# Reciprocal softmax sums in layer 1's attentions: eight fp32 transposes replaced by one bf16 turn and eight products of 48 rows

## The diff under test

GpSimd splits the reciprocals in three bf16 parts whose sum is the fp32 value, side by side as 48 columns (`inverse_parts`). TensorE turns them with one bf16 product with the identity into PSUM bank 6 (`wide_send`), and VectorE copies the 48 x 128 result to SBUF as bf16 (`send`). Eight bf16 products over those 48 rows, with a constant of ones and zeros as weights (`head_rows`, written once by `wide_pool_marks`), then add the parts and spread each head over its 64 rows of the output (`wide_widen`). Where the step has chunks of projections, TensorE does the turn between the first and the second, and VectorE copies after the next maxima; where it has none, VectorE copies ahead of them.

```diff
--- before.py
+++ after.py
@@ -1248,7 +1248,14 @@
         turned_bufs = [arena[:, E1 * FF1 + 4 * N:E1 * FF1 + 8 * N], mA[:, 0:4 * N]]
         outs = arena[:, E1 * FF1:E1 * FF1 + 4 * N].rearrange("p (b c q) -> p b c q", b=2, c=8)
         v_rep = mA[:, 4 * N:6 * N].rearrange("p (j n) -> p j n", n=DH)
-        inverse_spread = probT[:, 0, :, :].rearrange("p c n -> p (c n)")
+
+        inverse_room = probT[:, 0, :, :].rearrange("p c n -> p (c n)")
+        INVERSE = 3 * H
+        head_rows = inverse_room[0:INVERSE, 0:HALF].bitcast(BF16).rearrange("p (c n) -> p c n", c=8)
+        inverse_turned = inverse_room[0:INVERSE, HALF:HALF + P // 2].bitcast(BF16)
+        inverse_parts = inverse_room[:, 5 * P:5 * P + INVERSE // 2].bitcast(BF16).rearrange("p (k h) -> p k h", k=3)
+        inverse_rest = inverse_room[:, 6 * P:6 * P + H]
+        head_marks = inverse_room[0:INVERSE, 7 * P:7 * P + H]
         wide_inverse = probT[:, 1, :, :].rearrange("p c n -> p (c n)")
 
         class Wide:
@@ -1271,6 +1278,7 @@
 
                 self.normed = counted("normed", "normed", 2 * WINDOWS)
                 self.projected, self.staged = (counted(x, x, 4 * B) for x in ("projected", "staged"))
+                self.sent, self.sent_sb = counted("sent", "gathered", WINDOWS), counted("sent_sb", "stored", WINDOWS)
 
             def keys(self, u):
                 return P if self.causal and u // 4 % 2 == 0 else S
@@ -1322,14 +1330,20 @@
                                             start=not A.causal, stop=True, skip_group_check=A.causal)
             last.then_inc(A.scored.sem, 1)
 
-        def wide_widen(pe, A, w):
+        def wide_send(pe, A, w):
+
             until(pe, A.spread, w + 1)
             if w:
                 until(pe, A.normed, 2 * w)
             else:
                 until(pe, A.staged, 8)
+            nc.tensor.matmul(ps[0:INVERSE, 6, 0:P], inverse_parts.rearrange("p k h -> p (k h)"), identb[:, :], start=True,
+                             stop=True).then_inc(A.sent.sem, 1)
+
+        def wide_widen(pe, A, w):
+            until(pe, A.sent_sb, w + 1)
             for c in range(8):
-                last = nc.tensor.transpose(ps[:, 6 + c // 4, tile(c % 4)], inverse_spread[:, tile(c)], ident[:, :])
+                last = nc.tensor.matmul(ps[:, 6 + c // 4, tile(c % 4)], head_rows[:, c, :], inverse_turned, start=True, stop=True)
             last.then_inc(A.widened.sem, 1)
 
         def wide_weigh(pe, A, w, part):
@@ -1370,9 +1384,15 @@
             for n in range(WIDE_UNITS + 7):
                 if n + 1 < WIDE_UNITS:
                     wide_score(pe, A, n + 1)
-                for c in chunks_at(n):
+                widening = n % 4 == 1 and 5 <= n < WIDE_UNITS + 5
+                chunks = chunks_at(n)
+                for c in chunks[0:1]:
                     wide_project(pe, A, c)
-                if n % 4 == 1 and 5 <= n < WIDE_UNITS + 5:
+                if widening:
+                    wide_send(pe, A, (n - 5) // 4)
+                for c in chunks[1:]:
+                    wide_project(pe, A, c)
+                if widening:
                     wide_widen(pe, A, (n - 5) // 4)
                 if n % 4 == 2 and n >= 10:
                     wide_out(pe, A, (n - 10) // 4)
@@ -1443,12 +1463,22 @@
                                             wide_inverse.rearrange("p (c i q) -> p i c q", c=8, q=BLOCK)[:, i:i + 2],
                                             ALU.mult).then_inc(A.normed.sem, 1)
 
+            def send(w):
+                until(v, A.sent, w + 1)
+                nc.vector.tensor_copy(inverse_turned, ps[0:INVERSE, 6, 0:P]).then_inc(A.sent_sb.sem, 1)
+
             maxima(0)
             for n in range(WIDE_UNITS + 7):
                 if n % 4 == 1 and n >= 9:
                     normalise((n - 9) // 4)
+
+                sending = n % 4 == 1 and 5 <= n < WIDE_UNITS + 5
+                if sending and not chunks_at(n):
+                    send((n - 5) // 4)
                 if n + 1 < WIDE_UNITS:
                     maxima(n + 1)
+                if sending and chunks_at(n):
+                    send((n - 5) // 4)
                 if n % 4 == 0 and 4 <= n < WIDE_UNITS + 4:
                     w = (n - 4) // 4
                     until(v, A.exped, 4 * w + 4)
@@ -1460,13 +1490,23 @@
                     until(v, A.outed, w + 1)
                     add(w)
 
+        def wide_pool_marks(pool):
+
+            pool_link(pool, nc.gpsimd.tensor_tensor(head_marks, ident[0:INVERSE, 0:H], ident[0:INVERSE, H:2 * H], ALU.add))
+            pool_link(pool, nc.gpsimd.tensor_tensor(head_marks, head_marks, ident[0:INVERSE, 2 * H:3 * H], ALU.add))
+            pool_link(pool, nc.gpsimd.tensor_copy(head_rows.rearrange("p c (t d) -> p (c t) d", t=2),
+                                                  head_marks.unsqueeze(2).broadcast_to([INVERSE, H, DH])))
+
         def wide_pool(pool, A):
             for w in range(WINDOWS):
                 until(pool, A.inverted, w + 1)
                 if w:
-                    until(pool, A.widened, w)
-                nc.gpsimd.tensor_copy(inverse_spread.rearrange("p (h d) -> p h d", h=H),
-                                      rsum[:, w % 4, :].unsqueeze(2).broadcast_to([P, H, DH])).then_inc(A.spread.sem, 1)
+                    until(pool, A.sent, w)
+                sums_ = rsum[:, w % 4, :]
+                pool_link(pool, nc.gpsimd.tensor_copy(inverse_parts[:, 0, :], sums_))
+                pool_link(pool, nc.gpsimd.tensor_tensor(inverse_rest, sums_, inverse_parts[:, 0, :], ALU.subtract))
+                pool_link(pool, nc.gpsimd.tensor_copy(inverse_parts[:, 1, :], inverse_rest))
+                nc.gpsimd.tensor_tensor(inverse_parts[:, 2, :], inverse_rest, inverse_parts[:, 1, :], ALU.subtract).then_inc(A.spread.sem, 1)
 
         def wide_sp(sp, A):
             sp.wait_ge(A.v_sems[1], 1)
@@ -2405,6 +2445,7 @@
             nc.gpsimd.tensor_copy(up2[:, :, :].rearrange("p e n -> p (e n)"), mA[:, 0:E2 * HID2]).then_inc(narrowed, 1)
             nc.gpsimd.tensor_copy(dn2[:, :, :, :].rearrange("p e c n -> p (e c n)"),
                                   mA[:, E2 * HID2:E2 * HID2 + E2 * 2 * D]).then_inc(narrowed, 1)
+            wide_pool_marks(pool)
             wide_pool(pool, A1a)
             wide_pool(pool, A1b)
             l3_attn_pool(pool)
```

## The program it belongs to

```python
q = (h @ W_q).reshape(B, N, 16, 64).transpose(0, 2, 1, 3) * SCALE     # B = 4, N = 256
k, v = ...                                                            # (B, N, 64), for all heads
sim = jnp.einsum('bhid,bjd->bhij', q, k)
sim = jnp.where(causal, neg, sim)                                     # first attention only
attn = jax.nn.softmax(sim - sim.max(-1), axis=-1)
out = jnp.einsum('bhij,bjd->bhid', attn, v)
out = out.transpose(0, 2, 1, 3).reshape(B, N, 16 * 64) @ W_out
```

## Where the time went without the edit

| what | value |
|---|---|
| three runs | 729.01, 741.73, 801.53 us |
| median | 741.73 us |
| the profiled execution's own time | 726.56 us |
| its span on the slowest core (core 1) | 724.8 us |
| spans of the eight cores | 717.8 to 724.8 us |
| PE busy (matmuls) | 612.0 us, 84% |
| PEld busy (weight loads) | 414.0 us, 57% |
| DVE busy | 399.5 us, 55% |
| ACT busy | 318.8 us, 44% |
| POOL busy | 79.0 us, 11% |
| chain that ended last, by engine | PE 71%, DVE 14%, ACT 6%, issue 5%, DMA 4% |
| chain that ended last, line 1332 (the transposes) | 2% |

### One profiled run, no edit

The page is one execution under the profiler, slowest core; times in us unless marked ns, Lnnn a source line. Parts: engine busy times, 40 slices in busy tenths (PEclk is TensorE's granted clock), DMA queues, the critical chain, the costliest instruction groups (busy, mean ns, idle before and its releaser), DMA issues.

```text
span 724.8 us, 16578 instructions; the slowest of 8 cores (717.8 to 724.8 us)
## 1 busy us (share of the span) xinstructions
PE 612.0 (84%) x6986; PEld 414.0 (57%) x6986; DVE 399.5 (55%) x772; ACT 318.8 (44%) x962; POOL 79.0 (11%) x110
## 2 busy tenths in 40 slices
PE   5469998999999799997889999779866769957748
PEld 3236666433465567766557767649752247745536
DVE  2688733544543567774598889351445354413734
ACT  2227564211332867762687767212132424321441
POOL 0602110000001001010010011000032013210100
PEclk9859996999989999999999999979975569965978
DMA  8788605100201200000300000150040050040000
GB/s 191 164 186 243 200 2 165 68 1 0 98 1 19 42 2 2 2 2 2 59 1 2 3 2 2 58 176 1 2 141 0 10 123 4 4 177 0 1 1 4
DMA packets 34793, 39.16 MB, mean 54 GB/s; under 512 B 14240, under 2 KB 32416, under 8 KB 33824
## 3 DMA queue, kind: packets, MB, share of 16 engines
q1 hardware_dynamic: 34720, 38.11, 19.2%
HBM read 31.22 MB, written 4.78 MB: 50 GB/s over the span
## 4 chain that ended last, share of the span: by engine, by line
PE 71%; DVE 14%; ACT 6%; issue 5%; DMA 4%; SPq 1%; POOL 0%; DVEq 0%; ACTq 0%
PE ps L1321 6%; PE ps L1350 5%; PE ps L1121 4%; PE ps L1133 4%; PE ps L1122 4%; PE ps L1361 4%; PE ps L1305 4%; PE ps L330 2%; PE ps L774 2%; PE ps L1998 2%; PE ps L1649 2%; PE ps L1332 2%; DVE arena L1441 2%; PE ps L306 2%; PE ps L1628 2%
## 5 line engine op out<-in xcount | busy, mean ns | idle before, releaser
L1423 DVE TENSOR_REDUCE negmax<-ps 128x4 f32<-128x1024 f32 (+1 forms) x64 | 69.5, 1087 | 44.6 <-PE ps L1321 44.2
L1397 ACT ACTIVATE prob<-ps,negmax 128x256 f32<-128x256 f32 (+1 forms) x176 | 77.1, 462 | 23.8 <-DVE negmax L1423 23.8
L1150 ACT ACTIVATE prob<-ps 128x512 f32<-128x512 f32 (+1 forms) x36 | 19.8, 550 | 75.4 <-PE ps L1085 51.9
L1160 DVE TENSOR_TENSOR prob<-prob,ps 128x512 f32<-128x512 f32 (+1 forms) x36 | 22.6, 628 | 54.7 <-ACT prob L1150 54.6
L831 DVE TENSOR_REDUCE km<-ps 128x2 f32<-128x512 f32 x64 | 41.2, 685 | 11.2 <-PE ps L734 9.8
L1397 ACT ACTIVATE km<-ps,negmax 128x256 f32<-128x256 f32 (+1 forms) x80 | 35.1, 465 | 10.2 <-DVE negmax L1423 10.0
L1121 PE MATMUL ps<-hT,mA 128*128 128x512 f32 (+1 forms) x88 | 38.9, 528 | 0.7 <-DVE km L1060 0.5
L1397 ACT ACTIVATION_READ_ACCUMULATOR prob<-ps,negmax 128x1 f32 x176 | 38.8, 221 | 0.0
L1468 POOL COPY probT<-rsum 128x1024 f32<-128x1024 f32 x16 | 16.6, 1040 | 202.8 <-DVE rsum L1455 202.8
L1133 PE MATMUL ps<-prob,mA 128*128 128x512 f32 (+1 forms) x88 | 36.4, 510 | 2.4 <-DVE prob L1165 1.8
L1122 PE MATMUL ps<-hT,mA 128*128 128x512 f32 (+1 forms) x88 | 36.8, 502 | 0.0
(11 more groups left out here) (367 smaller groups left out, 1274.9 us busy)
## 6 DMA issues: line engine op xcount, KB each, us to landing
arena<-in_e SPq DMA_DIRECT2D x2, 4096.0 KB, 15.7
arena<-qkscratch SPq DMA_DIRECT2D x16, 256.0 KB, 5.7
qkscratch<-arena SPq DMA_DIRECT2D x16, 192.0 KB, 4.5
mA<-in_m SPq DMA_DIRECT2D x1, 3072.0 KB, 10.7
w<-in_w SPq DMA_DIRECT2D x1, 2240.0 KB, 19.3
mA<-v_all SPq DMA_DIRECT2D x32, 64.0 KB, 2.1
w<-in_relv SPq DMA_DIRECT2D x1, 2048.0 KB, 9.5
mA<-in_m SPq DMA_DIRECT2D x1, 1920.0 KB, 12.6
```

What stands on the lines that cost most here:

```text
L1160: nc.vector.tensor_tensor(a, g_sb[:, n % 2, 0:wide_], ps[:, M.gate_bank(n), 0:wide_], ALU.mult).then_inc(M.mixed, 1)
L1397: last = nc.scalar.activation(A.probs(u)[:, nk * i:nk * i + nk], ps[:, 2 * (u % 2) + p, :].rearrange("p (s k) -> p s k", s=2)[:, s, 0:nk], ...
L1423: nc.vector.tensor_reduce(negmax[:, u % 2, :], s, X, ALU.max, negate=True).then_inc(A.maxed.sem, 1)
```

## Forecast, written ahead of the run

TensorE was taken to bound most stretches, with hand-overs to VectorE between. Windows without chunks lose 2.5 us, those with chunks gain about 1: net 1.5 us slower (2 faster to 6 slower), 733 us, between 726 and 745; 0.93 for within 2%.

## On the chip

Slower: a run takes 0.66% more time than it did.

The changed kernel takes 734.94 us (median of 28 runs) against 729.46 for the kernel before (28 runs); the ratio is 1.0066, with a 95% interval of 1.005 to 1.0083. It is about 4.8 us slower, which is within 2%.

A forecast was written before the change was run, and what follows sets the result against it.

The forecast's parts named there:

- The price of the bare exchange: Layer 1's eight windows without chunks of projections: some 0.3 us more each, VectorE's next maxima 0.5 later; 2.5 us together.
- The turn: Windows without chunks: one TensorE turn of 48 columns ahead of the copy, about 0.23 us.
- the copy: VectorE's copy of the turned result, about 0.24 us; bare in windows without chunks, covered by projections in the others.
- an issue of 0.14: Windows without chunks: another issue between VectorE's copy and TensorE's products, 0.14 us.
- the products: Eight bf16 products of 48 rows in place of eight fp32 transposes: 0.7 to 0.9 us in windows without chunks.
- The windows with projections: Layer 1's eight windows with a chunk between turn and products: 0.1 to 0.2 us gained each, about 1 us together.
- GpSimd: Neutral: four small operations of 210 to 220 ns in place of one of 1,040.

## Looking back

### Why the prediction was wrong

The prediction said 1.5 us slower, within 2%, and 733 us. The direction came out, and so did that it stays within 2%; the effect is 4.8 us by the ratio, three times the forecast. That 733 lies within 2 us of the measured 734.94 is luck: it stands on a level of 731.5 us (733 - 1.5) for the kernel before, which took 729.46, and the excess there hides most of what the effect lacks.

The main cause is the exchange between TensorE and VectorE (turn, copy, products) in the eight windows that have no projections to cover it, together with a fall of TensorE's clock that comes with it. With the eight fp32 transposes put back in these windows alone, the kernel ran at 1.0005 (0.9976 to 1.0033) of the time before, against 1.0066 with the whole change. From the first maxima to the last normalise of the two attentions, the kernel before took 228.2 us and the core that grew least 233.1. Its 4.9 us are 3.2 for the bare exchange, 0.2 for the windows with projections and 1.6 for the clock.

- **The price of the bare exchange.** It was put at 0.3 us per window, 2.5 us for eight. It is 0.26 to 0.54 us, 3.2 us for eight. The mechanism was right, but the parts came out differently. The turn (0.23) was as foretold; the copy took 0.29 against 0.24; the hand-over back to TensorE took 0.05 against an issue of 0.14; the products took 0.62 against 0.7 to 0.9. Together they take 1.21 us for the 1.06 of the transposes, only 0.15 more. The sum had no term for the work right behind: the output product in the last window takes 2.00 us for 1.80, and in window 5 of the first attention the two bf16 products that open the scores take 0.33 for 0.22.
- **The windows with projections.** They were to give back 0.1 to 0.2 us each, 1 us in all. They give 0.11 in the second attention and cost 0.15 in the first, 0.2 us slower in all, so this term missed by 1.2 us. The copy is hidden as forecast and the eight products are at the cheap end of the forecast (0.49 to 0.55 us). The missed term is the turn between the projections: 0.17 us itself, and 0.20 because the projections run as 1.13 + 1.06 us and no longer as 1.99. That eats what the products save (0.87 - 0.49). The scores behind them decide the rest: in the second attention they took 0.97 us for 1.06, and in the first they open with two bf16 products that took 0.22 us after the transposes and 0.33 after the new products. With turn and copy left out and the products kept, these windows took 0.22 and 0.47 us less than before.
- **GpSimd.** Four small steps in place of one copy were called neutral, and they are: 1.06 us from the first start to the last end (421.42 to 422.48 us in one window) against 1.04.
- **The clock: the step that failed.** The sum took every duration at the clock of the kernel before, which was 1.00 in both attentions, and had no term for a change of it. In the changed kernel every core spent part of window 5 of the first attention at half clock, and the interval to its normalise grew from 11.91 to 13.75 us. On core 2 the output product took 3.42 us in place of 1.98 and the scores ahead of it 0.79 in place of 0.65; 1.58 us were lost. This is the largest of the three misses (0.7, 1.2 and 1.6 us). On five of eight cores a fall in the second attention cost 0.8 to 2.5 us more (11.84 us against 9.32 in the last window of core 2). With the first fall and the corrected two terms the sum is 3.2 + 0.2 + 1.6 = 5.0 us, for 4.9 on the core that grew least.

What brings the fall is settled only in part. It isn't the lesser height of the products alone, since it also came with the fp32 transposes kept and only the exchange added; nor the waiting for the copy alone, since it also came with turn and copy left out; and 0.54 us of filling products in the wait didn't keep it away. In each of these kernels one window near the end of the first attention lost about 1.6 us; with the transposes back in the windows without projections no window of the first attention did, though five of eight cores lost 1.64 us between the attentions. The Trainium skill, "TensorE: Matmul & The Clock Gate", section "What's actually happening", describes a clock that is gated between two levels by how busy TensorE has recently been; the rows agree on the two levels (0.50 and 1.00).

The eight cores of each trace differ in the time from the clock's last rise to their first maxima, and that tells two things more.

- **A shift in time alone can bring a fall.** With the transposes back in the windows without projections, TensorE's work from normalise 4 to the second attention is that of the kernel before, only 0.6 us later (4 x 0.15). In the two traces of that kernel the six cores whose first maxima came 26.38 to 26.65 us after the rise kept the clock between the attentions, and the ten at 26.67 to 27.00 us lost it. In the kernel before all eight (26.44 to 27.12 us) kept it; 0.6 us earlier in that stretch, they all lie on the side that keeps it. The same order sorts the second attention of the changed kernel: a fall on the way to normalise 6 at 26.60 and 26.63 us, on the way to normalise 7 at 26.71 to 26.80, and none at 26.85 to 26.93.
- **The shift isn't all.** Two cores of the changed kernel came to normalise 4 of the first attention 102.34 and 102.36 us after the rise and lost the clock in window 5. Four cores of the kernel with the transposes put back came there at 102.33 to 102.36 us and kept it. So what TensorE has to do in window 5 counts too; how much of it is less work and how much is waiting stays open.

No gain from the lesser height of the products is seen in the trace: a product of 48 rows took 223 ns, one of 64 rows 225 in the kernel before. The same page of the Trainium skill, section "LDWEIGHTS (loading the stationary operand)", says that a weight load is set by its columns and not by its rows. The trace agrees: a load of 48x128 bf16 took 97 ns, and the 128x128 bf16 load of the mask's products 97 ns.

The spans of the two profiled executions differ by only 2.6 us (727.4 against 724.8), although the attentions grew by 4.9 to 7.4. The rest of the program, from the last normalise on, took 256.8 to 260.0 us on the cores after and 260.4 to 264.5 before. It differs as much between the cores of one execution, most of it in layer 3, where the code is the same; in the changed kernel with the filling products, whose code there is the same too, it took 259.7 to 263.6. So the shorter rest isn't tied to the change, and the sum above explains the attentions, not the whole span.

### What to carry to other kernels

Splitting one long TensorE operation into a short one, a copy by another engine and a second short one loses where no independent work of TensorE stands between the two: here the bare exchange cost 0.59 us of hand-overs for 0.44 us of shorter products, and the work behind it took longer as well. Where such work stood there the copy was hidden, and the split still only came out even (0.11 us gained in one attention, 0.15 lost in the other), as the new operation interrupts a row of others. Count the places with cover, and price what the new operation interrupts and what runs right behind it. Where TensorE already waits in a stretch, look at the granted clock of every core before and after: one fall cost about 1.6 us here, more than the shorter products saved in any window (0.47 at most), and a shift of 0.6 us was enough to bring one.

### What was not expected of the hardware

- An exchange is short: from the end of a turn (TensorE, 48x128) over VectorE's copy to the next product 0.36 us (0.02 + 0.29 + 0.05).
- A bf16 product of 128 columns follows the next in a row of eight after 0.069 to 0.078 us (0.55 and 0.62 for eight), against 0.109 for an fp32 transpose of the same size (0.87 for eight, and 1.06 where TensorE had waited before them).
- Cutting a row of eight fp32 projections in two with one small bf16 product costs more than the product: 1.13 + 1.06 us for 1.99, beside the product's 0.17.
- The clock fell to half after small changes of the work, and the place of the fall moved with them: ahead of normalise 5 of the first attention in the changed kernel (13.75 us for 12.2), ahead of normalise 7 with the exchange added to the kernel before (10.79 us for about 9.1), and between the attentions, on five of eight cores, with the change kept only in the windows with projections (16.37 us for 14.73).
- Where it falls is not chance from core to core: the time from the clock's last rise to the first maxima sorted sixteen cores into those that lost it between the attentions (26.67 us and more) and those that kept it (26.65 and less).
